# One place for the score products of a row block, and block B11 loaded twice

## The chip, the core and the metric

One core of a Trainium2 chip runs the whole program in one launch. The metric is the device time of one execution in microseconds (us). Three runs of the kernel before gave 1457.85, 1458.49 and 1458.94 us; the median, 1458.49 us, is what the change is measured against.

## The reference, cut to what matters

`x` holds 128 graphs of 64 nodes with 1024 features, all in float32; `adj` is an integer adjacency matrix of 64 x 64 for each graph.

```python
output = einsum('bni,io->bno', x, weight)
q, k   = einsum('bni,io->bno', x, wq), einsum('bni,io->bno', x, wk)
alpha  = einsum('bno,bmo->bnm', q, k)
alpha  = softmax(maximum(alpha, 0.0) * (adj != 0), axis=1)
y      = x + einsum('bnm,bmo->bno', alpha, output)
return (y - mean(y)) / sqrt(var(y) + 1e-5)      # over the features
```

The kernel never forms q and k apart. It multiplies the two weights once, M = wq wk^T (1024 x 1024), and then needs for each graph the score x M x^T.

## The kernel before, in words

**Rows and blocks.** The 8192 rows of x are worked in eight row blocks (`s` from 0 to 7) of 1024 rows, each a 2 x 2 grid of blocks of 512 rows by 512 features: B11, B21, B22, B12. A block lies in the on-chip buffer `xr` as four tiles of 128 x 512 float32 (256 KB each, one DMA each). `xr` has room for the four blocks of one row block only, so a block of the next one is loaded where the old one was.

**The product with M** is done with seven block products in place of eight (Winograd's form of Strassen's scheme): P1 takes B11, P2 takes B21, P3 takes B22, and P6, P7, P4, P5 take sums of blocks. T2 = B22 - B12 + B11 is the operand of P6 and goes into T3 = B21 - T2, the operand of P4. T2 has a buffer of its own, `t2_raw`. TensorE runs them in the order P1, P2, P6, P7, P4, P5, P3. A product has four parts (`o` from 0 to 3) of twelve matmuls, because each float32 number is split into a high and a low part and three of the four cross products are formed (`passes`, L334 to L338): 48 matmuls of 128 x 512 a product, 336 a row block.

**Operands.** ScalarE copies the high part (`operand_hi`, L530), VectorE subtracts it for the low part (`operand_lo`, L706), into `op`, which has two slots used in turn. A slot comes free when the product before the last has ended (`slot_free`). T2 is made by VectorE: four subtractions (L712), then four additions of B11 (L709), then its four low parts (L706). The sums for P7, P4 and P5 are made by GpSimd (L955).

**Results.** The block products are added up into y1 (C11), y4 (C21), y3 (C22) and y2 (C12) by ScalarE copies and VectorE additions out of psum. The first of these additions for C11 (`first_block(0)`, L709) frees psum bank 4, which the last part of P2 (`o == 3`) writes: TensorE waits there for `c11_ready` (L445). On VectorE `first_block(0)` stands behind the four low parts of T2.

**Scores.** `score_block` (L393) multiplies one block of x with the y of the same block, graph by graph: 32 small float32 matmuls of 128 x 64, which the profile shows as 64 records on line L399. All four blocks of a row block add into psum bank 7. The softmax is begun by `softmax_shift` on VectorE, once `scored` says that the last one is done. In the kernel before the score blocks stand in two places: B11 and B21 behind the first part of P5 of the same row block, B22 and B12 behind the first part of P1 of the next one.

**What sets the order.** Everything is written out by hand for each engine, and semaphores join them. SyncE (SP) issues all DMAs in order: behind a wait everything later in its list waits too. After the eight row blocks come 32 pairs of tiles with the value weight, the attention and the layer norm; these are as they were.

Of the kernel before, what the change touches and what calls it, by code (L numbers as in the profile page):

```python
# [7 lines left out]
SGS = 8  # L8
ROWS = 8192
TILES = 4  # L10
# [10 lines left out]
B11, B21, B22, B12 = range(4)  # L21
# [9 lines left out]
def graph_attention_resnorm(nc: bass.Bass, x, x_t, adj_t, w_v, wq_t, wk_t, out):  # L31
# [9 lines left out]
    with ctx:  # L41
# [80 lines left out]
        m_s3, m_s2, m_s4, m_s1 = sem("m_s3"), sem("m_s2"), sem("m_s4"), sem("m_s1")  # L122

        x_landed = [[sem(f"x_landed{b}_{t}") for t in range(TILES)] for b in range(4)]
        op_hi, op_ready, prod_done = sem("op_hi"), sem("op_ready"), sem("prod_done")
        t2_half, t2_done, t_added = sem("t2_half"), sem("t2_done"), sem("t_added")
        p1_copied, u2_copied, u3_copied = sem("p1_copied"), sem("u2_copied"), sem("u3_copied")
# [23 lines left out]
        half_normed = sem("half_normed")  # L151


        def scored_first(s):
            return 2 * s + 1

        def scored_all(s):
            return 2 * s + (3 if s == SGS - 1 else 2)


        def slot(s, k):
# [44 lines left out]
        def _(sp):  # L206
# [29 lines left out]
            for s in range(SGS):  # L236
                if s > 0:
                    sp.wait_ge(scored, scored_all(s - 1))
                    for t in range(TILES):
                        for b in (B22, B12):  # L240
                            sp.dma_start(xr[:, b, t, :], x_block(s, t, b)).then_inc(x_landed[b][t], 16)
                    if s == SGS - 1:
                        sp.wait_ge(prod_done, products(s, P1, 3))
                        load_wv(mc_raw[0][:, 1, :, :], 0, 0)
                        load_wv(mc_raw[0][:, 0, :, :], 0, 1)
                        sp.wait_ge(prod_done, products(s, P2, 3))
                        load_wv(mc_raw[1][:, 1, :, :], 1, 0)
                        load_wv(mc_raw[1][:, 0, :, :], 1, 1)
                    store_attn(s - 1)
                    sp.wait_ge(attn_stored, 16 * s)  # L250
                    load_adj(s)
                if s < SGS - 1:
                    sp.wait_ge(scored, scored_first(s))
                    sp.wait_ge(t_added, 12 * s + 12)
                    land(s + 1, B11)
                    land(s + 1, B21)


            def load_xp(j):
# [28 lines left out]

            s = SGS - 1
            sp.wait_ge(attn_stored, 16)  # L290
            sp.wait_ge(scored, scored_first(s))
            sp.wait_ge(t_added, 12 * s + 12)
            load_xp(0)
            load_xp(1)
# [38 lines left out]
        def _(pe):  # L333
# [85 lines left out]
            for s in range(SGS):  # L419
                def ready(k):  # L420
                    pe.wait_ge(op_ready, pieces(s, k) + 4)
                    if s == 0:
                        pe.wait_ge(mc_lo, MC_AT[k])

                ready(P1)
                for o in range(4):
                    if s == 0:
                        pe.wait_ge(m_copied, 9 + o)
                    else:
                        pe.wait_ge(c12_ready, 4 * s - 3 + o)  # L430
                    product(s, P1, o, psum[:, o, :], True)
                    if o == 0 and s > 0:
                        pe.wait_ge(c22_ready, 4 * s)
                        pe.wait_ge(c12_ready, 4 * s)
                        score_block(B22, y3, False, False)
                        score_block(B12, y2, False, True).then_inc(scored, 1)
                ready(P2)
                for o in range(4):
                    if o == 0:
                        if s == 0:  # L440
                            pe.wait_ge(m_copied, 16)
                        else:
                            pe.wait_ge(c11_ready, 4 * s)
                    if o == 3:
                        pe.wait_ge(c11_ready, 4 * s + 1)  # L445
                    product(s, P2, o, psum[:, 4 + o % 3, :], True)
                ready(P6)
                for o in range(4):
                    pe.wait_ge(p1_copied, 4 * s + o + 1)
                    product(s, P6, o, psum[:, o, :], False)  # L450
                ready(P7)
                for o in range(4):
                    pe.wait_ge(u2_copied, 4 * s + o + 1)
                    product(s, P7, o, psum[:, o, :], False)
                ready(P4)
                for o in range(4):
                    pe.wait_ge(u3_copied, 4 * s + o + 1)
                    product(s, P4, o, psum[:, o, :], False)
                ready(P5)
                for o in range(4):  # L460
                    pe.wait_ge(c21_ready, 4 * s + o + 1)
                    product(s, P5, o, psum[:, o, :], True)
                    if o == 0:
                        pe.wait_ge(c11_ready, 4 * s + 4)
                        pe.wait_ge(c21_ready, 4 * s + 4)
                        wait(pe, scores_read, s)
                        score_block(B11, y1, True, False)
                        score_block(B21, y4, False, False).then_inc(scored, 1)
                ready(P3)
                for o in range(4):  # L470
                    pe.wait_ge(c22_ready, 4 * s + o + 1)
                    product(s, P3, o, psum[:, o, :], False)
                    if o == 0 and s == SGS - 1:
                        pe.wait_ge(c22_ready, 4 * s + 4)
                        score_block(B22, y3, False, False).then_inc(scored, 1)

            def pair_product(j, i, dst, first):
                k = ORDER[i]
# [49 lines left out]
        def _(act):  # L528
# [50 lines left out]
            for s in range(SGS):  # L579
                last = s == SGS - 1  # L580
                if s > 0:
                    block_hi(s, P2, B21)
                for o in range(4):
                    act.wait_ge(prod_done, products(s, P1, o))
                    copy(y1[:, o, :], psum[:, o, :]).then_inc(p1_copied, 1)
                slot_free(act, s, P6)
                for t in range(TILES):
                    act.wait_ge(t2_done, 4 * s + t + 1)
                    operand_hi(s, P6, t, t2_raw[:, t, :])
                if s > 0:  # L590
                    act.wait_ge(shifted, s)
                    nc.scalar.activation(score[:, :, :], score[:, :, :], ACT.Exp).then_inc(exp_done, 1)
                sum_hi(s, P7, 0)
                for o in range(4):
                    act.wait_ge(prod_done, products(s, P6, o))
                    if s == 0 and o == 0:
                        act.wait_ge(mc_lo, MC_AT[P4])
                    copy(y2[:, o, :], psum[:, o, :]).then_inc(u2_copied, 1)
                if s == 0:
                    split_hi(P5, mc_raw[P5][:, 1, :, :]).then_inc(mc_hi, 1)  # L600
                    split_hi(P3, mc_raw[P3][:, 1, :, :]).then_inc(mc_hi, 1)
                sum_hi(s, P4, 1)
                for o in range(4):
                    act.wait_ge(prod_done, products(s, P7, o))
                    copy(y3[:, o, :], psum[:, o, :]).then_inc(u3_copied, 1)
                sum_hi(s, P5, 2)
                if last:
                    act.wait_ge(wv_s2_made, 1)
                    split_hi(P6, wv_s2[:, :, :]).then_inc(wv_hi, 1)
                for o in range(4):  # L610
                    act.wait_ge(prod_done, products(s, P4, o))
                    copy(y4[:, o, :], psum[:, o, :]).then_inc(c21_ready, 1)
                block_hi(s, P3, B22)
                if not last:
                    block_hi(s + 1, P1, B11)
                else:
                    act.wait_ge(wv_s3, 1)
                    split_hi(P7, mc_raw[P7][:, 1, :, :]).then_inc(wv_hi, 1)
                    split_hi(P4, mc_raw[1][:, 0, :, :]).then_inc(wv_hi, 1)
# [84 lines left out]
        def _(dve):  # L704
# [79 lines left out]
            for s in range(SGS):  # L784
                last = s == SGS - 1
                if s > 0:
                    block_lo(s, P2, B21)
                    softmax_shift(s - 1)
                wait(dve, t_added, 12 * (s - 1) + 8)
                for t in range(TILES):  # L790
                    dve.wait_ge(x_landed[B22][t], 16 * (s + 1))
# [4 lines left out]
                    sub(t2_raw[:, t, :], xr[:, B22, t, :], xr[:, B12, t, :]).then_inc(t2_half, 1)  # L796
                for t in range(TILES):
                    dve.wait_ge(t2_half, 4 * s + t + 1)
                    add(t2_raw[:, t, :], t2_raw[:, t, :], xr[:, B11, t, :]).then_inc(t2_done, 1)

                def first_block(o):
# [38 lines left out]
                if last:  # L840
                    add(mc_raw[P5][:, 1, :, :], mc_raw[0][:, 0, :, :], mc_raw[1][:, 0, :, :]).then_inc(wv_s1, 1)
                if not last:
                    block_lo(s + 1, P1, B11)
                    for o in range(4):
                        dve.wait_ge(prod_done, products(s, P3, o))
                        add(y2[:, o, :], psum[:, o, :], y2[:, o, :]).then_inc(c12_ready, 1)
# [198 lines left out]
```

## Time and profile before

| | before |
|---|---|
| median of three runs | 1458.49 us |
| the profiled execution | 1459.55 us, of which its span is 1457.5 us |
| PE (TensorE matmul) busy | 1446.0 us, 99% of the span |
| DVE (VectorE) busy | 841.7 us, 58% |
| ACT (ScalarE) busy | 534.9 us, 37% |
| POOL (GpSimd) busy | 392.0 us, 27% |
| DMA, share of 16 engines | 31.5% |

The busy time of an engine is the union of its instructions. Matmuls overlap in the pipeline: one is shown with a duration of 0.39 us, but the next one starts 0.23 us later. So what a stretch of TensorE costs is read from starts, not from durations. SPq is SyncE's sequencer, where DMAs are issued. A row of the timeline joins neighbouring instructions of one kind (x8 are eight of them); a bracket at its end is the idle time of the engine before it and what ended that.

### The profile page before, as it was taken

Reading aid. Unit: us, or ns where it says so; the run is one execution under the profiler, and the core shown is the slowest. Engines: PE = TensorE matmul, PEld = TensorE weight load, DVE = VectorE, ACT = ScalarE, POOL = GpSimd, SP = SyncE. Lnnn points to the kernel's source line nnn. Section 1 sums busy time; section 2 is a strip of 40 time slices with the busy share of each in tenths; the row PEclk is TensorE's granted clock in tenths of the full one; section 3 lists DMA queues with packets and bytes.
Section 4 is the critical chain, followed back from the end, with each engine's and each line's share of the span. In section 5 each row is a group of like instructions: output and inputs, shape, how many; then the busy total and the mean of one; then the engine's idle time right before and its main releaser. Section 6 shows DMA issues by size and latency. Waiting matters only on the chain. (4 is left out here: it accounts for less than half of the span.)

```text
span 1457.5 us, 20912 instructions
## 1 busy us (share of the span) xinstructions
PE 1446.0 (99%) x8328; PEld 1157.6 (79%) x8328; DVE 841.7 (58%) x1261; ACT 534.9 (37%) x839; POOL 392.0 (27%) x297
## 2 busy tenths in 40 slices
PE   9999999999999999999999999999999999999997
PEld 7888888888888888888887777777777777777775
DVE  5247363545545353544678666666566656666664
ACT  5244232232323233232354443444344344434432
POOL 0105031130403113040355323332332333233330
PEclk9999999999999999999999999999999999999999
DMA  8010121112021111202433444534544454445333
GB/s 295 0 59 0 59 72 59 59 37 95 15 68 64 58 59 51 81 15 83 164 90 96 142 148 154 177 127 142 175 160 135 149 177 145 136 163 174 125 115 118
DMA packets 133808, 154.46 MB, mean 106 GB/s; under 512 B 83408, under 2 KB 85456, under 8 KB 133712
## 3 DMA queue, kind: packets, MB, share of 16 engines
q1 hardware_dynamic: 133712, 153.13, 31.5%
q8 instruction: 66, 1.08, 0.3%
q14 instruction: 30, 0.25, 0.1%
HBM read 117.44 MB, written 35.65 MB: 105 GB/s over the span
## 5 line engine op out<-in xcount | busy, mean ns | idle before, releaser
L336 PE MATMUL psum<-mc,vop 128*128 128x512 f32 x896 | 352.6, 394 | 1.2 <-DVE u L709 0.7
L336 PE MATMUL psum<-op,mc 128*128 128x512 f32 x896 | 350.5, 391 | 0.7 <-DVE op L706 0.6
L337 PE MATMUL psum<-mc,vop 128*128 128x512 f32 x896 | 349.0, 389 | 0.0
L338 PE MATMUL psum<-op,mc 128*128 128x512 f32 x896 | 348.8, 389 | 0.0
L337 PE MATMUL psum<-op,mc 128*128 128x512 f32 x896 | 348.7, 389 | 0.0
L338 PE MATMUL psum<-mc,vop 128*128 128x512 f32 x896 | 348.6, 389 | 0.0
L955 POOL TENSOR_TENSOR op_raw<-xr 128x512 f32<-128x512 f32 x64 | 98.6, 1573 | 496.7 <-PE psum L338 496.7
L336 PEld LDWEIGHTS psum<-mc,vop 128*128 128x128 f32 x896 | 168.1, 188 | 62.1 <-issue 26.0
L336 PEld LDWEIGHTS psum<-op,mc 128*128 128x128 f32 x896 | 168.1, 188 | 37.0 <-DVE op L706 1.1
L338 PEld LDWEIGHTS psum<-mc,vop 128*128 128x128 f32 x896 | 168.2, 188 | 35.3
L338 PEld LDWEIGHTS psum<-op,mc 128*128 128x128 f32 x896 | 168.2, 188 | 35.1
L337 PEld LDWEIGHTS psum<-op,mc 128*128 128x128 f32 x896 | 168.2, 188 | 34.4
L337 PEld LDWEIGHTS psum<-mc,vop 128*128 128x128 f32 x896 | 168.2, 188 | 33.7
L706 DVE TENSOR_TENSOR op<-op_raw,op 128x512 fp32r<-128x512 f32 x96 | 115.0, 1203 | 90.9 <-ACT op L530 84.7
L530 ACT ACTIVATE u<-psum 128x512 f32<-128x512 f32 x96 | 57.4, 598 | 245.0 <-PE psum L338 244.9
L706 DVE TENSOR_TENSOR vop<-xp,vop 128x512 fp32r<-128x512 f32 x96 | 98.4, 1025 | 74.3 <-ACT vop L530 73.2
L1006 POOL TENSOR_TENSOR rstd<-var_eps,minus_half 128x1 f32<-128x1 f32 x64 | 46.6, 728 | 346.1 <-DVE var_eps L885 346.1
L709 DVE TENSOR_TENSOR y<-psum,y 128x512 f32<-128x512 f32 x96 | 64.9, 686 | 126.5 <-PE psum L338 126.5
L709 DVE TENSOR_TENSOR rows<-psum,rows 128x512 f32<-128x512 f32 x128 | 87.6, 685 | 78.2 <-PE psum L415 78.2
L530 ACT ACTIVATE y<-psum 128x512 f32<-128x512 f32 x128 | 72.8, 593 | 136.7 <-PE psum L338 136.5
L955 POOL TENSOR_TENSOR tp<-xp 128x512 f32<-128x512 f32 x64 | 86.1, 1345 | 116.3 <-DVE vop L706 112.3
L706 DVE TENSOR_TENSOR vop<-tp,vop 128x512 fp32r<-128x512 f32 x128 | 87.4, 685 | 49.1 <-ACT vop L530 49.1
(84 smaller groups left out, 1486.4 us busy)
## 6 DMA issues: line engine op xcount, KB each, us to landing
xr<-x_t SPq DMA_DIRECT2D x128, 256.0 KB, 4.6
rows<-x SPq DMA_DIRECT2D x64, 512.0 KB, 4.3
out<-rows SPq DMA_DIRECT2D x63, 512.0 KB, 2.6
xp<-x_t SPq DMA_DIRECT2D x64, 256.0 KB, 3.4
xp<-x_t SPq DMA_DIRECT2D x128, 128.0 KB, 3.5
w_land<-wq_t SPq DMA_DIRECT2D x16, 256.0 KB, 7.7
w_land<-wk_t SPq DMA_DIRECT2D x16, 256.0 KB, 5.8
mc_raw<-w_v SPq DMA_DIRECT2D x4, 1024.0 KB, 6.7
```

Of the source, the lines that this page charges most:

```text
L336: nc.tensor.matmul(dst, left[0], right[0], start=first, stop=False, skip_group_check=chain)
L337: nc.tensor.matmul(dst, left[0], right[1], start=False, stop=False, skip_group_check=chain)
L338: return nc.tensor.matmul(dst, left[1], right[0], start=False, stop=last, skip_group_check=chain)
L530: return nc.scalar.activation(dst, src, ACT.Copy)
L706: return nc.vector.tensor_tensor(dst, src, hi.bitcast(f32), ALU.subtract)
L709: return nc.vector.tensor_tensor(dst, a, b, ALU.add)
L955: return nc.gpsimd.tensor_tensor(dst, a, b, ALU.subtract)
L1006: nc.gpsimd.tensor_tensor(rstd[:, j % 2, a:a + 1], var_eps[:, j % 2, a:a + 1], minus_half[:, :], ALU.pow)\
```

## The change

On TensorE all four score blocks of row blocks 0 to 6 go behind P3, the end of the row block; the last row block keeps its three places. Therefore B11 and B21 of a row block are read until its end, and their successors can't be loaded into `xr` before. B21 of the next block is now loaded at the end, with B22, B12 and B11. For P1 of the next row block, B11 is loaded a second time, earlier, into `t2_raw`, once T2 of this row block has been read by P6's operand and by GpSimd. VectorE runs `softmax_shift` ahead of the low parts of B21, and the additions of B11 in T2 get a wait for B11 in `xr`.

```diff
         def scored_all(s):
-            return 2 * s + (3 if s == SGS - 1 else 2)
+            return s + (3 if s == SGS - 1 else 1)
...
                     sp.wait_ge(scored, scored_all(s - 1))
+                    land(s, B21)
                     for t in range(TILES):
-                        for b in (B22, B12):
+                        for b in (B22, B12, B11):
                             sp.dma_start(xr[:, b, t, :], x_block(s, t, b)).then_inc(x_landed[b][t], 16)
...
                 if s < SGS - 1:
-                    sp.wait_ge(scored, scored_first(s))
-                    sp.wait_ge(t_added, 12 * s + 12)
-                    land(s + 1, B11)
-                    land(s + 1, B21)
+                    sp.wait_ge(op_ready, pieces(s, P6) + 4)
+                    sp.wait_ge(t_added, 12 * s + 8)
+                    for t in range(TILES):
+                        sp.dma_start(t2_raw[:, t, :], x_block(s + 1, t, B11)).then_inc(first_landed[t], 16)
...
                     product(s, P1, o, psum[:, o, :], True)
-                    if o == 0 and s > 0:
-                        pe.wait_ge(c22_ready, 4 * s)
-                        pe.wait_ge(c12_ready, 4 * s)
-                        score_block(B22, y3, False, False)
-                        score_block(B12, y2, False, True).then_inc(scored, 1)
...
                     product(s, P5, o, psum[:, o, :], True)
-                    if o == 0:
+                    if o == 0 and s == SGS - 1:
...
+                if s < SGS - 1:
+                    pe.wait_ge(c11_ready, 4 * s + 4)
+                    pe.wait_ge(c21_ready, 4 * s + 4)
+                    pe.wait_ge(c22_ready, 4 * s + 4)
+                    wait(pe, scores_read, s)
+                    score_block(B11, y1, True, False)
+                    score_block(B21, y4, False, False)
+                    score_block(B22, y3, False, False)
+                    pe.wait_ge(c12_ready, 4 * s + 4)
+                    score_block(B12, y2, False, True).then_inc(scored, 1)
...
                 if not last:
-                    block_hi(s + 1, P1, B11)
+                    slot_free(act, s + 1, P1)
+                    for t in range(TILES):
+                        act.wait_ge(first_landed[t], 16 * (s + 1))
+                        operand_hi(s + 1, P1, t, t2_raw[:, t, :])
...
                 if s > 0:
+                    softmax_shift(s - 1)
                     block_lo(s, P2, B21)
-                    softmax_shift(s - 1)
...
                     dve.wait_ge(t2_half, 4 * s + t + 1)
+                    dve.wait_ge(x_landed[B11][t], 16 * (s + 1))
                     add(t2_raw[:, t, :], t2_raw[:, t, :], xr[:, B11, t, :]).then_inc(t2_done, 1)
...
                 if not last:
-                    block_lo(s + 1, P1, B11)
+                    for t in range(TILES):
+                        operand_lo(s + 1, P1, t, t2_raw[:, t, :])
```

On TensorE, where row block 0 passes into row block 1, the kernel before has (op against mc0 is P1; y3 and y2 are the score blocks B22 and B12; x31 and x32 are matmuls in a row):

```order
L336 MATMUL psum<-op_73,mc0_49 128x512
L337 MATMUL psum<-op_73,mc0_49 128x512
L338 MATMUL psum<-op_73,mc0_49 128x512
L399 MATMUL psum<-y3_77,xr_72 64x64 [waits c12_ready,c22_ready]
L399 MATMUL psum<-y3_77,xr_72 64x64 x31
L399 MATMUL psum<-y2_76,xr_72 64x64 x32
L336 MATMUL psum<-op_73,mc0_49 128x512 [waits c12_ready]
```

And in the changed kernel on TensorE at the same passage (mc6 is P3; y1 and y4 are B11 and B21):

```order
L338 MATMUL psum<-op_73,mc6_55 128x512
L399 MATMUL psum<-y1_75,xr_72 64x64 [waits c22_ready,c21_ready,c11_ready]
L399 MATMUL psum<-y1_75,xr_72 64x64 x31
L399 MATMUL psum<-y4_78,xr_72 64x64 x32
L399 MATMUL psum<-y3_77,xr_72 64x64 x32
L399 MATMUL psum<-y2_76,xr_72 64x64 [waits c12_ready]
L399 MATMUL psum<-y2_76,xr_72 64x64 x31
L336 MATMUL psum<-op_73,mc0_49 128x512 [waits c12_ready,op_ready]
```

Four score blocks now stand together ahead of P1, with nothing of P1 before them.

On SyncE, the DMAs of row block 1 in the kernel before (L209 loads B11 and B21, L241 loads B22 and B12):

```order
L209 DMA xr<-x_t 128x512 [waits t_added,scored]
L209 DMA xr<-x_t 128x512 x7
L241 DMA xr<-x_t 128x512 [waits scored]
L241 DMA xr<-x_t 128x512 x7
L234 DMA attn_d<-score 128x512 [waits weighted]
```

And on SyncE in the changed kernel (L256 is the early B11, L207 is B21, L240 is B22, B12 and B11 tile by tile):

```order
L256 DMA t_raw<-x_t 128x512 [waits t_added,op_ready]
L256 DMA t_raw<-x_t 128x512 x3
L207 DMA xr<-x_t 128x512 [waits scored]
L207 DMA xr<-x_t 128x512 x3
L240 DMA xr<-x_t 128x512 x12
L232 DMA attn_d<-score 128x512 [waits weighted]
```

Sixteen loads now hang on the last score matmul of a row block, where eight did; the last B12 tile is the fifteenth of them, and was the eighth.

On VectorE the changed kernel has, from the end of row block 0 to T2 of row block 1 (L770 to L779 and the L720 on score are `softmax_shift`, L714 the low parts, t_raw is T2):

```order
L770 TENSOR_SCALAR edge<-adj_int 128x512 [waits adj_loaded]
L775 SCALAR_TENSOR_TENSOR score<-psum,edge 128x512 [waits edge_ready,scored]
L779 TENSOR_REDUCE peak<-score 128x8 [waits scores_read]
L720 TENSOR_TENSOR score<-score,peak 128x512 [waits softmax_step]
L714 TENSOR_TENSOR op<-xr,op 128x512 [waits op_hi] x4
L720 TENSOR_TENSOR t_raw<-xr 128x512 [waits x_landed3_0,x_landed2_0,t_added]
L720 TENSOR_TENSOR t_raw<-xr 128x512 [waits x_landed3_1,x_landed2_1]
L720 TENSOR_TENSOR t_raw<-xr 128x512 [waits x_landed3_2,x_landed2_2]
L720 TENSOR_TENSOR t_raw<-xr 128x512 [waits x_landed3_3,x_landed2_3]
```

The low parts of B21 stood ahead of the softmax and now stand behind it; what follows (the additions, T2's low parts, `first_block`) is in the order of before.

## Rows read from the trace of the kernel before

**Rows 1.** The page's first part: busy us (share of the span) and instructions of each engine.
```profile
PE 1446.0 (99%) x8328; PEld 1157.6 (79%) x8328; DVE 841.7 (58%) x1261; ACT 534.9 (37%) x839; POOL 392.0 (27%) x297
```

**Rows 2.** Timeline of PE, a group of two score blocks: start, duration (us), engine, line, instruction.
```profile
261.52 0.39 PE L338 MATMUL psum<-op,mc 128*128 128x512 f32 x1
261.84 3.95 PE L399 MATMUL psum<-y,xr 128*64 128x64 f32 x128
265.72 0.50 PE L336 MATMUL psum<-op,mc 128*128 128x512 f32 x1
266.05 0.39 PE L337 MATMUL psum<-op,mc 128*128 128x512 f32 x1
```

**Rows 3.** Timeline of PE, a group of one score block, in the last row block.
```profile
756.88 0.39 PE L338 MATMUL psum<-op,mc 128*128 128x512 f32 x1
757.20 2.08 PE L399 MATMUL psum<-y,xr 128*64 128x64 f32 x64
...
759.55 0.39 PE L337 MATMUL psum<-op,mc 128*128 128x512 f32 x1
```

**Rows 4.** Timeline of DVE, row block 2: last C12 addition, T2, first C11 additions.
```profile
259.23 0.69 DVE L709 TENSOR_TENSOR y<-psum,y 128x512 f32<-128x512 f32 x1 [2.03 <-PE psum L338]
...
275.25 0.69 DVE L712 TENSOR_TENSOR t_raw<-xr 128x512 f32<-128x512 f32 x1 [0.59 <-DMA xr<-x_t]
...
280.68 1.28 DVE L709 TENSOR_TENSOR y<-psum,y 128x512 f32<-128x512 f32 x2
```

**Rows 5.** Timeline of PE, row block 2: the matmul with which P2's last part begins.
```profile
282.17 0.39 PE L336 MATMUL psum<-op,mc 128*128 128x512 f32 x1
```

**Rows 6.** Timelines of PE and DVE, row block 1: P2's last part.
```profile
197.21 0.39 PE L338 MATMUL psum<-op,mc 128*128 128x512 f32 x1
197.62 0.50 PE L336 MATMUL psum<-op,mc 128*128 128x512 f32 x1
197.97 0.40 PE L337 MATMUL psum<-op,mc 128*128 128x512 f32 x1
...
196.89 1.87 DVE L709 TENSOR_TENSOR y<-psum,y 128x512 f32<-128x512 f32 x3
```

**Rows 7.** Timeline of SPq: issue of the eight loads of B22 and B12.
```profile
181.10 4.29 SPq L241 DMA_DIRECT2D xr<-x_t  x8
...
265.83 3.65 SPq L241 DMA_DIRECT2D xr<-x_t  x8
...
518.95 3.65 SPq L241 DMA_DIRECT2D xr<-x_t  x8
...
687.70 4.33 SPq L241 DMA_DIRECT2D xr<-x_t  x8
```

**Rows 8.** Timeline of DVE: subtractions that waited for those loads.
```profile
188.89 0.69 DVE L712 TENSOR_TENSOR t_raw<-xr 128x512 f32<-128x512 f32 x1 [0.56 <-DMA xr<-x_t]
...
191.46 0.69 DVE L712 TENSOR_TENSOR t_raw<-xr 128x512 f32<-128x512 f32 x1 [0.57 <-DMA xr<-x_t]
...
526.99 0.69 DVE L712 TENSOR_TENSOR t_raw<-xr 128x512 f32<-128x512 f32 x1 [0.57 <-DMA xr<-x_t]
...
696.69 0.69 DVE L712 TENSOR_TENSOR t_raw<-xr 128x512 f32<-128x512 f32 x1 [0.60 <-DMA xr<-x_t]
```

**Rows 9.** Timelines of SPq and ACT, program start: first load's issue; copies as loads land.
```profile
0.74 0.39 SPq L224 DMA_DIRECT2D w_land<-wq_t  x1
...
3.41 0.63 ACT L530 ACTIVATE wq<-w_land 128x512 fp32r<-128x512 f32 x1 [1.39 <-DMA w_land<-wq_t]
...
9.44 1.29 ACT L530 ACTIVATE wk_front<-w_land 128x512 fp32r<-128x512 f32 x2
...
14.79 0.63 ACT L530 ACTIVATE wq<-w_land 128x512 fp32r<-128x512 f32 x1
```

**Rows 10.** Timelines of ACT and DVE, row block 2: high and low parts of B21.
```profile
259.28 2.20 ACT L530 ACTIVATE op<-xr 128x512 fp32r<-128x512 f32 x4 [8.68 <-PE psum L338]
...
259.95 2.50 DVE L706 TENSOR_TENSOR op<-xr,op 128x512 fp32r<-128x512 f32 x4
```

More of the change, by code:

```diff
@@ L124, in graph_attention_resnorm @@
         x_landed = [[sem(f"x_landed{b}_{t}") for t in range(TILES)] for b in range(4)]
+        first_landed = [sem(f"first_landed{t}") for t in range(TILES)]
         op_hi, op_ready, prod_done = sem("op_hi"), sem("op_ready"), sem("prod_done")
@@ L151, in graph_attention_resnorm @@
         half_normed = sem("half_normed")
-        def scored_first(s):
-            return 2 * s + 1
         def scored_all(s):
-            return 2 * s + (3 if s == SGS - 1 else 2)
+            return s + (3 if s == SGS - 1 else 1)
         def slot(s, k):
@@ L290, in _ @@
             sp.wait_ge(attn_stored, 16)
-            sp.wait_ge(scored, scored_first(s))
+            sp.wait_ge(scored, scored_all(s) - 2)
             sp.wait_ge(t_added, 12 * s + 12)
```

## The prediction

> **What bounds the kernel now.** I read the page's first part, then the timeline of TensorE around the score products, then the timelines of SPq, VectorE and ScalarE between the end of a row block and P6 of the next. TensorE is busy for 99% of the span [rows 1], so only two things move the time: what TensorE issues, and a wait that makes it stop. Its ordinary pitch: from 266.05, the second matmul after a score group, to 282.17, the first of P2's last part, are 71 matmuls [rows 2, 5], so 16.12 / 71 = 0.227 us from start to start; a part of twelve takes 2.72 us and a product 10.9 us.
>
> The rows also show how little is spare. P2's last part waits for `first_block(0)`, which stands on VectorE behind T2 and its low parts. In row block 2 VectorE begins it at 280.68 [rows 4]; in row block 1 TensorE resumed 0.73 us after that start (196.89 to 197.62, rows 6). Row block 2 was therefore free at 281.41 and needed at 282.17: 0.76 us of margin. In row block 1 the loads were later and TensorE did stop: 197.21 to 197.97 is 0.76 us for two pitches, 0.31 us lost. The chain behind that is: last score matmul, SyncE issues the loads, the last tile of B12 lands, T2, low parts, `first_block(0)`, P2's last part.
>
> **The change, part by part.**
>
> *Fewer switches into score groups.* From the last large matmul before a group of two blocks to the second one after it is 266.05 - 261.52 = 4.53 us [rows 2]; with one block 759.55 - 756.88 = 2.67 us [rows 3]. A block alone is the difference, 1.86 us. What is left, 4.53 - 2 x 1.86 = 0.81 us, less two ordinary pitches (0.45), is the price of going in and out: 0.36 us. Before, row blocks 0 to 6 have two groups each, afterwards one: 7 x 0.36 = 2.5 us gained. The score work itself is unchanged.
>
> *The wait for C12 inside the group.* The last block waits for the addition that follows P3's last part. It starts at 259.23 and takes 0.69 us [rows 4]; P3 ends where P1 begins, twelve matmuls before the score group, 261.52 - 11 x 0.227 = 259.02 [rows 2]. The addition is thus through 0.9 us after P3's end, and the three blocks ahead take 3 x 1.86 = 5.6 us. I cost it at nothing; uncovered it would be 0.9 us a row block.
>
> *The early B11 in `t2_raw`.* Four more loads a row block, issued in P7 or P4 and needed behind P5, over 20 us later (two products), while the eight loads that stood there before are gone. SyncE's wait for them has nothing urgent behind it but the loads at the block's end. P1's high and low parts come in the same places as before. Nothing.
>
> *B21 now lands at the end of the row block.* It is first in the queue. In the slowest row block the fourth load was used 188.89 - 181.10 = 7.79 us after the first issue [rows 7, 8]. Its high part takes 0.55 us (2.20 for four) and the low part ended 0.97 us after the high parts (262.45 against 261.48) [rows 10]: ready 9.3 us after issue. P2 begins a product, 10.9 us, after P1. Covered with 1.6 us to spare in the worst row seen. `softmax_shift`, now ahead of these low parts, runs while B21 is on its way.
>
> *T2 later against P2: the term that decides.* Two things meet. First, P1's first part stood ahead of the score group and the loads were issued behind both; now all of P1 comes after. From the first matmul after the group to P2's last part are 282.17 - 265.72 = 16.45 us [rows 2, 5], plus the 2.72 us of P1's first part that now come after it: 19.17 us. The issue stands 0.11 us after that first matmul (265.83 against 265.72) [rows 2, 7], so the due time is 19.06 us after the first issue. Second, the last tile of B12 is the fifteenth load, not the eighth. Let D be the time from the first issue to the last subtraction of T2. From there to the start of `first_block(0)` VectorE takes 280.68 - 275.25 = 5.43 us [rows 4], and TensorE resumes 0.73 us later. It stops when D + 6.16 is over 19.06: when D is over 12.90 us. A stop also costs 0.12 us at the restart (197.62 to 197.97, against 0.227) [rows 6].
>
> D is not in the trace; two rows bound it. The seven groups of eight loads before have D from 8.04 (518.95 to 526.99) to 10.36 us (181.10 to 191.46), the last has 8.99; the mean of the seven is 9.19 [rows 7, 8]. Seven more loads at the pace of the program's start, where the eighth was copied at 9.44 and the sixteenth at 14.79 [rows 9], 0.67 us each, add 4.68: D is 13.87 on average, from 12.72 to 15.04. Taken block by block, six of seven pass 12.90, by 6.9 us together; with six restarts 7.7 us. The other row is the start itself, loads of the same 256 KB issued back to back: the fifteenth at 14.79 - 0.67 = 14.12, 13.38 us after the first issue at 0.74 [rows 9]. That gives 0.48 + 0.12 = 0.60 us a row block, 4.2 us. I take 1.0 us a row block, 7.0 us, nearer to the seven groups, which load the same tensor at the same place of the program.
>
> In the Trainium skill, page "DMA: Bandwidth & Descriptors", section "Specifications", HBM's limit for a core is about 358 GB/s, and section "Anatomy of one DMA" gives a fixed 2.0 us. By these, an estimate, fifteen loads of 262,144 bytes land after 11.0 + 2.0 = 13.0 us, which would make the loss 7 x 0.2 = 1.5 us. The trace's pace, 0.67 us a load, is 391 GB/s and so a little faster than that limit; what it has besides are pauses among the first loads, which that sum leaves out.
>
> After the stop nothing else is late: T2's low parts are done before `first_block(0)`, and GpSimd's operand for P7 starts only when P2 has ended, so it shifts along with TensorE.
>
> **The sum.** -2.5 (switches) - 0.3 (the stop in row block 1, contained in the new ones) + 7.0 = +4.2 us. The profiled execution took 1459.55 us, of which 1457.5 are span; it becomes 1463.75. The median of the runs lies 1.06 us below the profiled one, so I forecast 1462.7 us.
>
> **Rivals.**
>
> *No new stop.* Without pauses D would be the first landing, 3.41 - 0.74 = 2.67, plus fourteen times 0.67: 12.05 us, below the 12.90. Then only the gains remain: 1458.49 - 2.8 = 1455.7 us, not slower. It decides at the pauses: under 0.85 us of them in fifteen loads. For it: the smallest of the seven groups, 8.04, has 0.7 us more than 2.67 + 7 x 0.67 = 7.36. Against it: the mean of the seven has 1.8 us more, and the program's start 1.3 (13.38 against 12.05).
>
> *Pauses in the second half of the queue too.* If the 1.8 us of the first eight loads return in the next seven, D is 15.7 us, the stop 2.9 us, seven of them 20.4, and the time 1458.49 + 17.6 = 1476.1 us. For it: twice as many loads are in flight. Against it: from the eighth to the sixteenth the program's start goes at an even pace.
>
> *B21 late for P2.* If the fourth load came as late as the eighth of row block 1 did (10.36), B21 would be ready 11.9 us after issue, 1 us late in each row block. But P2 as a whole would then start later and the stop at its last part would shrink by as much, so the time stays about 1463.
>
> *The group waits for C12,* or the switch costs more in a longer group: up to 7 x 0.9 us, for which no row speaks: 1469.
>
> **How the numbers follow.** Forecast 0.66 (its own range, for 0.3 to 1.9 us of stop a row block, is 1457.8 to 1469); no new stop 0.17; pauses in both halves 0.13; B21 late 0.02; the group waits 0.02. The range 1455.6 to 1471 leaves out most of the second rival and hardly anything below. A measurement of this kernel tells about 0.2% from no change, 2.9 us. Faster than that needs more than the whole gain of 2.8 us: 0.06, out of the first rival. Within it lie the rest of that rival, 0.11, and the part of the forecast with stops under 0.8 us a row block, 0.22: 0.33. Slower: 0.61.
>
> **What would show it.** In the new profile: seven score groups of 256 records, each about 7.8 us from the last large matmul before it to the first after it; in row blocks 1 to 7 one new wait on TensorE, at P2's last part, for the y addition, of about 1 us in most of them; the last subtraction of T2 13 to 14.5 us after the first of sixteen issues; no wait at P2's first part or at P1. The forecast is wrong if that subtraction starts before 12.9 us in most row blocks, or if a wait at another place is as large.

## The result, and the profile after

The changed kernel takes 1464.08 us in the median of six runs (1463.48 to 1467.37), the kernel before beside it 1458.72. The ratio is 1.0041, with a 95% interval from 1.0027 to 1.0055: slower by 0.27% to 0.55%, where 1462.7 us was forecast. The profiled execution took 1463.48 us with a span of 1461.4. One of the six runs of the kernel before took 5276.10 us and has no part in the ratio; the other five lie between 1457.85 and 1459.26.

The timeline of PE shows the first joined group (start, duration in us, engine, line, instruction), and then P2's last part in row block 1; [rows 2, 6] are the same places before.

```profile
169.20 0.39 PE L338 MATMUL psum<-op,mc 128*128 128x512 f32 x1
169.52 7.68 PE L399 MATMUL psum<-y,xr 128*64 128x64 f32 x256
177.13 0.50 PE L336 MATMUL psum<-op,mc 128*128 128x512 f32 x1
177.47 0.39 PE L337 MATMUL psum<-op,mc 128*128 128x512 f32 x1
...
196.08 0.39 PE L338 MATMUL psum<-op,mc 128*128 128x512 f32 x1
197.43 0.50 PE L336 MATMUL psum<-op,mc 128*128 128x512 f32 x1 [0.96 <-DVE y L717]
197.76 0.39 PE L337 MATMUL psum<-op,mc 128*128 128x512 f32 x1
```

A joined group of four blocks takes 177.47 - 169.20 - 0.45 = 7.82 us more than ordinary matmuls would; two groups of two took 2 x (4.53 - 0.45) = 8.16 [rows 2]. That is the gain, 0.34 us in each of seven row blocks. Some 19 us later TensorE stands still until VectorE's y addition: 197.76 - 196.08 is 1.68 us for two pitches, 1.23 us lost.

SPq's timeline shows the sixteen loads of row block 1, issued in one go; eight were [rows 7]:

```profile
177.24 3.05 SPq L207 DMA_DIRECT2D xr<-x_t  x4
180.34 5.79 SPq L240 DMA_DIRECT2D xr<-x_t  x12
```

VectorE's timeline shows what hangs on them; it answers to [rows 4, 8]:

```profile
178.70 0.69 DVE L720 TENSOR_TENSOR score<-score,peak 128x512 f32<-128x512 f32 x1
...
191.26 0.69 DVE L720 TENSOR_TENSOR t_raw<-xr 128x512 f32<-128x512 f32 x1 [1.34 <-DMA xr<-x_t]
191.87 2.49 DVE L717 TENSOR_TENSOR t_raw<-t_raw,xr 128x512 f32<-128x512 f32 x4
194.28 2.49 DVE L714 TENSOR_TENSOR op<-t_raw,op 128x512 fp32r<-128x512 f32 x4
196.69 1.88 DVE L717 TENSOR_TENSOR y<-psum,y 128x512 f32<-128x512 f32 x3
```

The last subtraction waits for its load until 191.26, 14.02 us after the first issue (D in the prediction), and 196.69, the first y addition, is 5.43 us later. In the seven row blocks D is 14.02, 13.93, 13.15, 15.25, 13.71, 12.98 and 13.83, 13.84 us on average; the stops are 1.23, 1.14, 0.37, 2.46, 0.92, 0.19 and 1.05 us, 7.36 us together. In the view of waits (who waited for whom: total us, times, longest) the line `PEld psum L336 <- DVE y L709: 1.3, 2, 0.9` of before has become

```profile
PEld psum L336 <- DVE y L717: 9.3, 8, 2.6
```

and no other wait of TensorE on this stretch is new. Seven of the eight are the stops; the eighth, 0.9 us, is there before the change too.

The sum by the two profiles: +7.36 stops, -0.31 for before's own, -2.4 for the groups is +4.65. The spans differ by 3.9, because the changed kernel's run reached row block 0 earlier (P1's first matmul at 92.29 against 93.08), ahead of anything that the change touches.

### The profile page after: what moved, and what is told of

It is laid out like the page before. It is cut to its first block and busy times, and to the rows that moved or that the text cites. A ratio compares the mean times of both kernels' runs of the same rounds, so it can differ in the third digit from the quotient of the medians.

```text
span 1461.4 us, 20971 instructions
## 1 busy us (share of the span) xinstructions
PE 1444.3 (99%) x8328; PEld 1156.7 (79%) x8328; DVE 842.8 (58%) x1261; ACT 535.5 (37%) x839; POOL 392.0 (27%) x297
## 5 line engine op out<-in xcount | busy, mean ns | idle before, releaser
L336 PE MATMUL psum<-op,mc 128*128 128x512 f32 x896 | 350.5, 391 | 6.2 <-DVE y L717 5.4
L336 PE MATMUL psum<-mc,vop 128*128 128x512 f32 x896 | 352.6, 394 | 1.2 <-DVE u L717 0.7
L336 PEld LDWEIGHTS psum<-mc,vop 128*128 128x128 f32 x896 | 168.1, 188 | 62.1 <-issue 26.0
L336 PEld LDWEIGHTS psum<-op,mc 128*128 128x128 f32 x896 | 168.2, 188 | 44.6 <-DVE y L717 8.4
L714 DVE TENSOR_TENSOR op<-op_raw,op 128x512 fp32r<-128x512 f32 x96 | 115.1, 1204 | 90.9 <-ACT op L535 84.7
L714 DVE TENSOR_TENSOR vop<-xp,vop 128x512 fp32r<-128x512 f32 x96 | 98.3, 1025 | 74.3 <-ACT vop L535 73.3
L714 DVE TENSOR_TENSOR vop<-tp,vop 128x512 fp32r<-128x512 f32 x128 | 87.5, 686 | 49.0 <-ACT vop L535 49.0
L535 ACT ACTIVATE op<-op_raw 128x512 fp32r<-128x512 f32 x96 | 60.4, 632 | 127.9 <-POOL op_raw L965 127.9
```

Of the source, the lines that this page charges most:

```text
L336: nc.tensor.matmul(dst, left[0], right[0], start=first, stop=False, skip_group_check=chain)
L535: return nc.scalar.activation(dst, src, ACT.Copy)
L714: return nc.vector.tensor_tensor(dst, src, hi.bitcast(f32), ALU.subtract)
```

## The experiments

Times are medians, and each ratio is against the kernel before, run on the same chip. Four stood beside before at 1458.49 us: the first two, "B11 last" and "B12 last". The other four stood on a second chip, beside before at 1458.77.

**The first C11 addition ahead of T2's low parts.**

```diff
-                if s == 0:
-                    first_block(0)
+                first_block(0)
+                if s == 0:
                     m_lo(P6, m_a11[:, :, :])
...
-                for o in range(0 if s > 0 else 1, 4):
+                for o in range(1, 4):
                     first_block(o)
```

> The changed kernel with one edit on VectorE: the first addition for C11 stands ahead of T2's four low parts instead of behind them. My theory: the changed kernel loses 7.4 us in seven stops at P2's last part and gains 2.4 us by one score group fewer in seven row blocks. Without the stops it takes before - 2.4 - 0.3 (before's own stop) = about 2.7 us less than before, some 1455.8 against 1458.5, and 7.4 us less than the changed kernel; no gap above 0.35 us at P2's last part. Rival A (the sixteen loads in a row slow something else, or the stop only moves on to P6, whose low parts now come 0.6 us later): the time stays within 2 us of the changed kernel's, 1462 to 1464, with gaps at P6's first matmul. Rival B (no gain from one group in place of two): without stops it is equal to before, 1458.2.

Measured: 1456.05 us (11 runs, 1455.17 to 1456.36), ratio 0.9981 (0.9973 to 0.9990). It is faster than both kernels. VectorE in row block 1, where the loads were even later than in the changed kernel (the last subtraction 14.49 us after the first issue at 177.70):

```profile
192.19 0.69 DVE L720 TENSOR_TENSOR t_raw<-xr 128x512 f32<-128x512 f32 x1 [1.30 <-DMA xr<-x_t]
192.80 2.49 DVE L717 TENSOR_TENSOR t_raw<-t_raw,xr 128x512 f32<-128x512 f32 x4
195.21 0.68 DVE L717 TENSOR_TENSOR y<-psum,y 128x512 f32<-128x512 f32 x1
195.81 2.48 DVE L714 TENSOR_TENSOR op<-t_raw,op 128x512 fp32r<-128x512 f32 x4
```

and TensorE passes P2's last part (the fourth of these) without a gap:

```profile
196.08 0.39 PE L336 MATMUL psum<-op,mc 128*128 128x512 f32 x1
196.31 0.39 PE L337 MATMUL psum<-op,mc 128*128 128x512 f32 x1
196.53 0.39 PE L338 MATMUL psum<-op,mc 128*128 128x512 f32 x1
196.76 0.39 PE L336 MATMUL psum<-op,mc 128*128 128x512 f32 x1
```

The loads are unchanged; the place of one 0.69 us addition decides. Rival A falls: nothing moved on to P6.

**The same edit in the kernel before.**

> The kernel before with the same edit on VectorE. My theory: only the one stop in row block 1 goes, 0.3 us, so 1458.2 against 1458.5, which can't be told from no change; the difference to the changed kernel with this edit is then the pure worth of seven groups joined, 2.4 us. Rival B (joined groups are worth nothing): both kernels with this edit take the same time. A third possibility, that this order of VectorE is worth something by itself in every row block, would show here as more than 1 us.

Measured: 1458.83 us, ratio 1.0003 (0.9994 to 1.0012). Its waits show one stop for a y addition fewer. So the order alone is worth nothing that can be measured there, and the 2.8 us between the two kernels with this edit are worth of the change itself.

**The group split in two again,** on top of the first experiment; B11 and B21 are taken out of the group at the end and put into P3's loop:

```diff
+                    if o == 2 and s < SGS - 1:
+                        pe.wait_ge(c11_ready, 4 * s + 4)
+                        pe.wait_ge(c21_ready, 4 * s + 4)
+                        pe.wait_ge(c22_ready, 4 * s + 4)
+                        wait(pe, scores_read, s)
+                        score_block(B11, y1, True, False)
+                        score_block(B21, y4, False, False)
```

> The changed kernel with the first C11 addition early on VectorE (so without stops at P2's last part), and with the group of four score blocks split in two: B11 and B21 behind the third part of P3, B22 and B12 behind the fourth. The loads are issued at the same place as with one group. My theory: one more way into and out of a group costs 0.36 us in each of seven row blocks, 2.5 us more than the kernel with the early addition alone (1456.05), so 1458.5, equal to before. The rival (joining the groups is worth nothing, and the 2.4 us came from something else): 1456.0.

Measured: 1458.80 us (11 runs), ratio 1.0002 (0.9993 to 1.0010), 2.75 us above the first experiment's kernel, where 2.5 was expected. The two stood on different chips; against the kernel before beside each, the difference is 2.47 us. Loads, VectorE's order and the missing stops are the same in both, so the joined groups are what gains. One of the two groups, on PE:

```profile
173.87 0.39 PE L338 MATMUL psum<-op,mc 128*128 128x512 f32 x1
174.19 3.95 PE L399 MATMUL psum<-y,xr 128*64 128x64 f32 x128
178.07 0.50 PE L336 MATMUL psum<-op,mc 128*128 128x512 f32 x1
178.40 0.39 PE L337 MATMUL psum<-op,mc 128*128 128x512 f32 x1
```

It takes 4.53 us, as in [rows 2].

**B11 last among the sixteen loads.**

```diff
-                        for b in (B22, B12, B11):
+                        for b in (B22, B12):
                             sp.dma_start(xr[:, b, t, :], x_block(s, t, b)).then_inc(x_landed[b][t], 16)
+                    land(s, B11)
```

> The changed kernel with the sixteen loads in another order: B21, then B22 and B12 tile by tile, then the four tiles of B11. The last B12 tile is the 12th load instead of the 15th, but the last addition waits for the 16th. From the landings in the changed kernel's trace (16th at 13.5 to 15.8 us after the first issue) the first C11 addition starts 3.1 us after the 16th landing and TensorE resumes 0.73 us later: 17.3 to 19.6 us against a due time of 19.06, one stop of about 0.7 us in seven row blocks. My theory: about 6.7 us less than the changed kernel, 2 us less than before, 1456.5. Rival A (the number of loads in a row matters, not which one T2 waits for): no change against the changed kernel, about 1464.

Measured: 1456.43 us, ratio 0.9984 (0.9975 to 0.9993), 7.65 us less than the changed kernel by the medians. D is 11.39 to 12.85 us, below 12.90 everywhere. Two stops are left, 0.22 us in row block 2 and 0.27 us in row block 7. There the additions of T2 wait for B11, the last of the loads: the four take 2.66 us in place of 2.49 in row block 7, whose first issue is at 681.58:

```profile
694.39 0.69 DVE L721 TENSOR_TENSOR t_raw<-xr 128x512 f32<-128x512 f32 x1 [0.66 <-DMA xr<-x_t]
695.07 2.66 DVE L718 TENSOR_TENSOR t_raw<-t_raw,xr 128x512 f32<-128x512 f32 x4
697.65 2.49 DVE L715 TENSOR_TENSOR op<-t_raw,op 128x512 fp32r<-128x512 f32 x4
```

The same number of bytes in the same queue costs no more than these two stops, 0.49 us, once the last subtraction waits for the twelfth load.

**B12 last.**

```diff
-                        for b in (B22, B12, B11):
+                        for b in (B22, B11, B12):
```

> The changed kernel with B11 loaded ahead of B12 in each tile's turn, so that the last B12 tile is the 16th load and not the 15th. My theory: the last subtraction of T2 comes 0.65 us later in each row block, every one of the seven stops grows by that, 4.6 us more than the changed kernel, about 1468.5, 10 us above before. Rival A (not T2's chain): the changed kernel's time, 1464, since the same sixteen loads are issued at the same moment.

Measured: 1474.45 us (four runs, 1469.69 to 1478.35), ratio 1.0107 (1.0088 to 1.0126): the right direction, but 10.4 us above the changed kernel in place of 4.6. In its profile D is 14.29 to 15.47 us, 14.72 on average, 0.88 more than in the changed kernel, and the stops sum to 13.5 us, 6.2 more. The rest was not expected: after two of the stops TensorE's clock was lowered. The mean granted clock of a run goes with its time, 0.997 at 1469.69 us and 0.993 at 1478.35. Row block 4 on PE:

```profile
454.00 0.39 PE L338 MATMUL psum<-op,mc 128*128 128x512 f32 x1
456.80 0.50 PE L336 MATMUL psum<-op,mc 128*128 128x512 f32 x1 [2.42 <-DVE y L717]
457.14 0.50 PE L337 MATMUL psum<-op,mc 128*128 128x512 f32 x1
457.44 0.63 PE L338 MATMUL psum<-op,mc 128*128 128x512 f32 x1
457.86 0.63 PE L336 MATMUL psum<-op,mc 128*128 128x512 f32 x1
```

and by stretches (length, then busy time of PE, PEld, which loads the weights, DVE, ACT and POOL, then the granted clock, the DMA share and GB/s):

```profile
452.00:456.70 4.70, 2.38 (x11) 1.65 (x9) 4.70 (x9) 2.90 (x5) 0.00 (x0) 1.00 0.00 0
457.20:460.60 3.40, 3.40 (x10) 2.62 (x9) 0.74 (x2) 0.00 (x0) 0.00 (x0) 0.51 0.00 0
461.00:464.00 3.00, 3.00 (x15) 2.47 (x14) 1.20 (x2) 0.63 (x1) 2.51 (x3) 1.00 0.00 0
```

Matmuls then start 0.43 us apart in place of 0.23, at 0.51 of the full clock, which is the lower of its two levels, 1.2 GHz. Each time that cost 1.6 us.

**Loads held back,** to ask after chain and clock with longer stops:

```diff
                     land(s, B21)
+                    sp.wait_ge(prod_done, products(s, P1, 1))
```

> The changed kernel with the loads of B22, B12 and B11 held back until the second part of P1 is done, about 5.8 us after the first issue in place of 1.9. It asks two things. First the chain: the last subtraction of T2 should come at 16 to 17.5 us, 2.9 us later than in the changed kernel, and each stop at P2's last part be 3.5 to 4.5 us, 28 us together: about 1484.5. Second, TensorE's clock: in the kernel with B12 last two of seven stops (2.4 and 2.8 us) were followed by eight matmuls at a start-to-start distance of 0.427 us in place of 0.227, 1.6 us lost each, while a stop of 2.6 us in the changed kernel was not. If longer stops bring this about more often, it follows each of the seven here: 11 us more, 1495. If it hangs on something else, it follows two or none: 1485 to 1488.

Measured: 1497.78 us in its one run, 39.0 above before. D is 16.2 to 17.9 us. The stops are 3.4 to 5.1 us, 28.9 together, and all seven are followed by matmuls 0.43 us apart. 39.0 less the stops (28.9 - 2.4 - 0.3) leaves 12.8 us, 1.8 for each. One of them:

```profile
281.00:286.50 5.50, 5.50 (x26) 4.42 (x24) 1.77 (x3) 0.00 (x0) 0.00 (x0) 1.00 0.52 198
286.80:291.50 4.70, 0.00 (x0) 0.00 (x0) 4.70 (x9) 2.90 (x5) 0.00 (x0) 0.80 0.01 2
292.00:296.00 4.00, 4.00 (x10) 3.06 (x10) 0.73 (x2) 0.00 (x0) 0.00 (x0) 0.50 0.00 0
```

**Softmax and B21's low parts in the old order,** in the changed kernel:

```diff
-                    softmax_shift(s - 1)
                     block_lo(s, P2, B21)
+                    softmax_shift(s - 1)
```

> The changed kernel with one part undone: the low parts of B21 ahead of softmax_shift on VectorE, as before the change. My theory: the last subtraction of T2 waits for its load 13 to 15 us after the first issue; the softmax is then through at about 9.5 us, so nothing changes: 1464, within 1 us. Rival: VectorE's work between the issue and T2 sets when T2 is ready; then the first subtractions come 2 us later and the time rises by up to 2 us a row block, to 1478.

Measured: 1465.06 us (four runs, 1463.58 to 1468.47), ratio 1.0040 (1.0024 to 1.0055), as the changed kernel. The last subtraction of T2 still ends a wait for its load (row block 1, first issue at 177.25):

```profile
187.12 0.69 DVE L720 TENSOR_TENSOR score<-score,peak 128x512 f32<-128x512 f32 x1
187.73 1.29 DVE L720 TENSOR_TENSOR t_raw<-xr 128x512 f32<-128x512 f32 x2
189.31 0.69 DVE L720 TENSOR_TENSOR t_raw<-xr 128x512 f32<-128x512 f32 x1 [0.29 <-DMA xr<-x_t]
191.30 0.69 DVE L720 TENSOR_TENSOR t_raw<-xr 128x512 f32<-128x512 f32 x1 [1.30 <-DMA xr<-x_t]
```

The first two subtractions are late now, the last one isn't: VectorE's work ahead of T2 is off the path.

**Both repairs.**

> Both repairs together in the changed kernel: the first C11 addition early, and B11 last among the sixteen loads. My theory: each alone already takes the stops away but for 0.4 us, so together they bring nothing more: 1455.7 to 1456.1, no stop at P2's last part. If a cost of the long queue of loads were left beside the stops, it would go on shrinking: under 1455.

Measured: 1456.02 us (11 runs), ratio 0.9983 (0.9974 to 0.9992), the same as with the early addition alone. With the stops gone the order of the sixteen loads no longer matters. The 2.75 us below before are what the groups (2.4) and before's own stop (0.3) account for, so no other cost of the longer queue can be seen.

## Why the prediction was right, step by step

- *The place.* The new stop is at P2's last part in each of row blocks 1 to 7, behind T2 and its low parts, and nowhere else. Taking the addition out of that chain, or T2's loads forward in the queue, removes it or leaves 0.5 us of it; putting them further back makes it grow.
- *D.* 13.87 us from seven groups of eight loads plus seven more at 0.67 us; measured 13.84. The program's start, 13.38, was the lower of the two rows, and the groups at the same place of the program were the better guide. That the two agree to 0.03 us is in part luck. The eighth load landed 8.80 us after the first issue on average, where it was 9.10 before, and the next seven took 4.94 us in place of 4.68: in row blocks 2 and 5 there was a pause in the second half too, which made it 5.4 us. To that extent the rival of pauses in both halves was true. The estimate of 13.0 us by the figures of the Trainium skill, "DMA: Bandwidth & Descriptors", sections "Specifications" and "Anatomy of one DMA", has none of these pauses and came out below six of seven row blocks; the measurement decides. The second section gives its 2.0 us for DMAs issued by GpSimd, and these are issued by SyncE; the first load of the program was used 2.67 us after its issue, 2.0 us more than the pace of 0.67 [rows 9].
- *The stops.* 7.0 us taken, 7.36 in the profile.
- *The switches.* 2.5 us forecast; 0.34 us a group in the profile, 2.75 us by splitting the groups again, or 2.47 with each kernel set against before on its own chip. In row blocks 2 to 6, from P1's first matmul to the next row block's, the kernel before takes 84.37 us and the changed kernel with the addition early 84.00, which is 0.37 us for each.
- *What was costed at nothing,* C12's wait inside the group, the early B11, B21 for P2, was nothing: none of them appears as a wait of TensorE.
- *Not foreseen.* The time came out 1.4 us over the forecast, within its range. The forecast for the profiled execution was 1463.75, and it took 1463.48; that they are so near is luck, for the earlier start of 0.79 us hides that the sum was 0.45 us too small (+4.2 for +4.65). The median was put 1.06 us below the profiled execution, as before the change, and lies 0.60 us above it. A lowered clock after a longer stop was not among the rivals. The changed kernel's profile has none, even after its stop of 2.46 us, where the granted clock from 453.50 to 457.00 us was 1.00. Its slowest run, 1467.37, has no profile. Its mean granted clock of 0.999 speaks against a lowered clock: the other five have 0.998 or 0.999, and the kernel with B12 last, with two such stretches in its profile, has 0.996. What lengthened that run stays open.

## What to carry to other kernels

Where one engine is 99% busy, a change that gains by regrouping its work also moves the moment at which buffers come free: count which load in the new queue each consumer waits for, and compare its landing with the due time to a tenth of a microsecond. A margin of 0.76 us before was the warning. And when a stop appears, look first for something short that stands behind the late work for no reason of data: moving one 0.69 us addition turned 5.4 us of loss into 2.4 us of gain.

## What the runs showed of the hardware

A stop of TensorE can cost more than its length. After stops of 3.4 to 5.1 us the granted clock was 0.50 in seven of seven cases. After stops of 1.8 to 2.7 us it fell in four cases (2.0, 2.1, 2.3 and 2.7 us) and not in five others (1.8, 1.8, 2.0, 2.1 and 2.5 us), so length alone does not decide in this span; what does stays open. Two stops alike show it. The first is in the kernel with the old softmax order, at P2's last part of row block 2; the second is in the kernel with the split groups, early among the pairs of tiles:

```profile
281.37 0.39 PE L338 MATMUL psum<-op,mc 128*128 128x512 f32 x1
283.53 0.50 PE L336 MATMUL psum<-op,mc 128*128 128x512 f32 x1 [1.77 <-DVE y L717]
285.31 0.63 PE L336 MATMUL psum<-op,mc 128*128 128x512 f32 x1
285.73 0.63 PE L337 MATMUL psum<-op,mc 128*128 128x512 f32 x1
```

```profile
786.04 0.39 PE L338 MATMUL psum<-mc,vop 128*128 128x512 f32 x1
788.25 0.50 PE L336 MATMUL psum<-mc,vop 128*128 128x512 f32 x1 [1.82 <-DVE u L718]
789.75 0.39 PE L336 MATMUL psum<-mc,vop 128*128 128x512 f32 x1
789.97 0.39 PE L337 MATMUL psum<-mc,vop 128*128 128x512 f32 x1
```

After the first, matmuls start 0.43 us apart; after the second, 0.23 us. The clock can fall within the stop (0.80 on average from 286.80 to 291.50 us with the loads held back) or some matmuls after it (two of them at 457 us with B12 last).

The Trainium skill, "TensorE: Matmul & The Clock Gate", section "Part 1: The HAM clock gate", says that the default is the lower clock and that activity releases it. The trace agrees: in each of these cases six to eleven matmuls start 0.43 us apart, and then, with no further wait, they start 0.23 us apart again. The joined groups of small score matmuls by themselves kept 1.00 (169.6 to 177.0 us in the changed kernel's windows).
